# A two-layer decoder on eight cores: the filler products of the second self attention's rounds left out, and VectorE's lower halves of the head weights made one step later

## What was changed

The fills behind the scores and the turns of round 0, behind the scores of round 1 (two fills for each of four slots in each case) and behind the scores of rounds 2 to 7 (one fill for two of the slots) are left out. Of each head's preparation, VectorE makes the lower half at the next point of the order, together with the first third of the next head, and for the last head behind all points. TensorE and ScalarE keep their order of the preparation.

```diff
         FILL = {"x0_pause": 1, "oT1": 1, "ln3": 1, "normed": 2, "quant_x": 3, "quant_xT": 1, "qkv1": 1, "rope": 2, "low1": 3,
-                "qT1": 1, "kT1": 1, "kT1_pause": 4, ("a1", 0, "scores"): 2, ("a1", 0, "turn"): 2, ("a1", 1, "scores"): 2,
-                "quant_o": 3, "out_a1": 2}
+                "qT1": 1, "kT1": 1, "kT1_pause": 4, "quant_o": 3, "out_a1": 2}
         FILL_NORM = 6
         WARM, WARM_MORE = 11, 8
-        ROUND_FILL = {(("a1", r, "scores"), j) for r in range(2, H1 // HPB) for j in (0, HALF)}
...
                 front(j, stage)
-                fill(FILL.get(stage, 0) + ((stage, j) in ROUND_FILL))
+                fill(FILL.get(stage, 0))
                 if (stage, j) in PREPARE:
                     prepare_head(PREPARE[stage, j])
...
                 if (stage, j) == (ROUND_AT, 0):
                     round_weights()
-                if (stage, j) in PREPARE:
-                    prepare_head(PREPARE[stage, j])
+                if PREPARE.get((stage, j), 0) > 0:
+                    prepare_head(PREPARE[stage, j] - 1)
...
                 if (stage, j) == ("hid_a", SLOTS - 1):
                     ones_row(0)
+            prepare_head(3 * HX - 1)
             walk(ITEMS)
```

## The program it belongs to

```python
x = _layernorm(x + _L0_attn_ref(...))    # cumulative linear attention
x = _layernorm(x + _L0_xattn_ref(...))   # causal attention, 16 heads
x = _layernorm(x + _L0_ffn_ref(...))
x = _layernorm(x + _L1_attn_ref(...))    # here
x = _layernorm(x + _L1_xattn_ref(...))   # 16 heads over the 1444 keys
x = _layernorm(x + _L1_ffn_ref(...))

def _L1_attn_ref(x, w_norm, w_qkv, w_out):            # NH, NKV, HD = 32, 8, 8
    x_norm = x * rsqrt(mean(x * x) + EPS) * w_norm
    qkv = bit_linear(x_norm, w_qkv)                   # both sides rounded to a grid
    q, k = apply_rotary(q), apply_rotary(k)
    scores = einsum('bkgsd,bktd->bkgst', qg, k) / sqrt(HD)
    scores = where(causal, scores, -inf)
    out = einsum('bkgst,bktd->bkgsd', softmax(scores), v)
    return bit_linear(out, w_out)

def _L1_xattn_ref(hidden_q, kv_c, Wq, w_kc_q, w_kc_kv, W_qr, W_kr, Wo):
    q_big = einsum('bshk,hkq->bshq', (hidden_q @ Wq.T), w_kc_q)
    q_r = einsum('bshq,hqr->bhsr', q_big, W_qr)
    k_r = einsum('bld,hdr->bhlr', rope(kv_c), W_kr)
    attn = softmax(einsum('bhsr,bhlr->bhsl', q_r, k_r))
    ctx_c = einsum('bhsl,bld->bhsd', attn, rope(kv_c))
    return einsum('bhsd,hkd->bshk', ctx_c, w_kc_kv) @ Wo.T
```

## Where the time went without the edit

| what | us |
|---|---|
| median of 3 runs (lowest to highest) | 518.47 (517.35 to 576.94) |
| the profiled execution's own time | 517.58 |
| its span on the slowest core (core 1) | 515.8 |
| TensorE busy | 480.1 (93%) |
| VectorE busy | 343.5 (67%) |
| ScalarE busy | 228.1 (44%) |
| GpSimd busy | 286.8 (56%) |
| 360 products of the fills | 52.9 |

### Its profile

How to read it: one execution, slowest core, us unless ns; L and a number is a source line. 1 busy time by engine, 2 the same in 40 slices (tenths; PEclk the granted TensorE clock), 3 DMA queues, 4 the chain that set the end, 5 groups by cost and what they waited for, 6 DMA issues and landing times.

```text
span 515.8 us, 10819 instructions; the slowest of 8 cores (511.3 to 515.8 us)
## 1 busy us (share of the span) xinstructions
PE 480.1 (93%) x4180; PEld 334.6 (65%) x4180; DVE 343.5 (67%) x647; ACT 228.1 (44%) x630; POOL 286.8 (56%) x285
## 2 busy tenths in 40 slices
PE   8989899898899999888999999999999999999995
PEld 6866568876777777665556556765567655655574
DVE  1676767467437998788678877668856588676142
ACT  2623443124434566522555554536545355455411
POOL 9154511125157667320888997529866188687601
PEclk9999999999789999999999999999999999999999
DMA  7970000005412222300000000000000000000000
GB/s 205 287 181 1 1 1 1 1 2 159 148 37 72 72 74 72 119 1 1 2 1 11 6 1 1 1 11 15 0 1 3 5 20 1 0 2 1 2 1 17
DMA packets 13933, 19.88 MB, mean 39 GB/s; under 512 B 2571, under 2 KB 10024, under 8 KB 13882
## 3 DMA queue, kind: packets, MB, share of 16 engines
q1 hardware_dynamic: 13882, 19.18, 13.1%
HBM read 18.20 MB, written 0.41 MB: 36 GB/s over the span
## 4 chain that ended last, share of the span: by engine, by line
PE 69%; DVE 14%; ACT 7%; issue 4%; POOL 3%; DMA 2%; SPq 0%; ACTq 0%; POOLq 0%; DVEq 0%
PE psum L644 65%; DVE pmax L1501 4%; PE psum L748 2%; ACT prob_ring L1040 2%; POOL scores L1662 1%; DVE xf_tok L1268 1%; PE psum L690 1%; DMA prob_ring<-in_head_w 1%; DMA ident_sb<-in_ident 1%; ACT probsT L1040 1%; DVE stat L1260 1%; PE psum L841 1%; DVE kblock L1443 1%; ACT hid L1040 1%; ACT parts L1040 0%
## 5 line engine op out<-in xcount | busy, mean ns | idle before, releaser
L1040 ACT ACTIVATE prob_ring<-psum 120x400 f32<-120x400 f32 (+2 forms) x224 | 101.1, 466 | 137.0 <-PE psum L644 134.0
L1662 POOL TENSOR_TENSOR scores<-scores,prob_ring 120x800 f32<-120x800 f32 x63 | 119.3, 1893 | 19.3 <-ACT prob_ring L1040 13.5
L1501 DVE TENSOR_REDUCE pmax<-psum 100x2 f32<-100x960 f32 (+1 forms) x96 | 107.8, 1155 | 19.9 <-PE psum L644 19.7
L644 PE MATMUL psum<-prob_ring,ctx_tok 120*64 120x200 f32 (+1 forms) x768 | 75.6, 339 | 0.0
L644 PE MATMUL psum<-q_hl,hid 128*120 128x400 f16 (+1 forms) x192 | 69.7, 363 | 3.2 <-ACT q_hm L1040 1.1
L644 PEld LDWEIGHTS psum<-prob_ring,ctx_tok 120*64 120x64 f32 (+1 forms) x768 | 50.8, 136 | 18.6 <-issue 7.1
L644 PEld LDWEIGHTS psum<-q_hl,hid 128*120 128x120 f16 (+1 forms) x192 | 25.2, 131 | 42.9 <-issue 22.7
L644 PE MATMUL psum<-ones,ident_b 128*128 128x256 bf16 x360 | 52.9, 280 | 0.0
L644 PE MATMUL psum<-q_hm,kblock 65*121 65x400 f16 (+1 forms) x144 | 48.1, 334 | 0.0
L1662 POOL TENSOR_TENSOR scores<-prob_ring 121x800 f32<-121x800 f32 x16 | 30.1, 1882 | 24.6 <-ACT prob_ring L1040 24.2
L644 PE MATMUL psum<-hid,q_hl 64*100 64x480 f16 (+1 forms) x96 | 35.2, 392 | 5.9 <-DVE pmax L1501 2.6
(11 more groups left out here) (197 smaller groups left out, 915.5 us busy)
## 6 DMA issues: line engine op xcount, KB each, us to landing
prob_ring<-in_head_w SPq DMA_DIRECT2D x16, 288.0 KB, 2.8
f_W<-in_L_ffn_W SPq DMA_DIRECT2D x2, 1024.0 KB, 11.4
prob_ring<-in_head_w SPq DMA_DIRECT2D x16, 96.0 KB, 2.8
ctx_tok<-in_ctx SPq DMA_DIRECT2D x4, 360.0 KB
a_weights<-in_a_weights SPq DMA_DIRECT2D x2, 512.0 KB, 5.3
prob_ring<-in_head_w SPq DMA_DIRECT2D x16, 64.0 KB, 3.3
f_W<-in_L_ffn_w_gate SPq DMA_DIRECT2D x2, 512.0 KB, 4.5
a_weights<-in_L_ffn_w_up SPq DMA_DIRECT2D x2, 512.0 KB, 4.6
```

The source lines that it names most:

```text
L644: return nc.tensor.matmul(out, lhsT, rhs, start=start, stop=stop)
L1040: return nc.scalar.activation(out, in_, func, **kw)
L1501: V.tensor_reduce(pmax[:, heads:UH:UH // 2, piece:piece + 1], w[0:T, :, 0:chunk_at((piece + 1) * CPIECE) - chunk_at(piece * CPIECE)], AX.X ...
L1662: G.tensor_tensor(psums[0:K, :, :], old[0:K, :, :], prob[g % 4][0:K, :, :], ALU.add)\
```

## On the chip

New time over old: 0.9867, so faster.

The changed kernel takes 0.9867 of the time of before, 95% interval 0.982 to 0.991: about 6.9 us less of 520. The medians over all executions, 520.77 and 521.19 us, lie only 0.1% apart, because in 7 of the 12 executions of the changed kernel a core or a die ran at a lower clock, which the ratio leaves out. In the profiled execution this is core 7; core 1 stands for the others, and core 7 is read by itself further down.

The account below looks back on a forecast made before the run. The prediction took TensorE to set the pace in the second self attention's rounds, VectorE close behind. Of 5.0 and 2.5 us of fills it kept 3.5 and 1.0: 518.5 - 4.5 = 514.0 us, range 510.8 to 518.5.

Parts of the forecast that it names:

- What a fill costs: Second self attention's rounds: each two-product fill delays the next mask product by 0.21 us; 36 fills cost TensorE 7.5 us.
- How much of it comes back: Rounds of the second self attention: 3.5 of 5.0 us kept in rounds 0 and 1, 1.0 of 2.5 us later.
- The later lower halves: In the rounds, removing VectorE's wait for ScalarE (14.3 us in 6 waits) gives 0 to 0.5 us, none counted.
- The way to the other side: In the rounds without fills, TensorE's clock halves for 20 us, costing about 10 us: 524 us; slower by over 2%: 0.03.

## Afterwards

### Why the prediction was right

The forecast was 4.5 us less, with 510.8 to 518.5 us as the range; measured were about 6.9 us less, 511.6 us on the scale of the 518.5 that it began from. The main cause is the one named: the fills stood in TensorE's own stream while TensorE set the pace. With the 36 fills alone left out and everything else as before, the kernel took 0.9841 of the time, and the eight rounds took 58.6 us instead of 65.6 on the fastest core. With VectorE's later lower halves alone it took 0.9973, and the rounds stayed at 65.6 us.

**What a fill costs: right.** The prediction read 0.21 us for a fill of two products from the start of the fill to the start of the product behind it, not from the 0.38 us that the fill counts as busy. Three kernels with the later halves, on their fastest cores, give the price: 65.63 us for the rounds with all 36 fills, 60.77 with the 12 late ones, 58.77 with none. So the 24 early fills (rounds 0 and 1) cost 4.86 us, 0.20 each, and the 12 late ones (rounds 2 to 7) 2.0 us, 0.17 each. The Trainium skill, "Perfetto Trace Analysis", opens with the warning that matmul busy time is a bad metric for how close a kernel is to its limit, since matmuls are pipelined. The trace agrees: from the first to the ninth of the rounds' 32 mask products, with which the scores stages begin, TensorE was busy 97% of the time both before (17.79 of 18.30 us) and after (13.56 of 13.94 us), with 42 fewer products.

**How much of it comes back: too small.** The prediction kept 3.5 of 5.0 us in rounds 0 and 1, because part of the fills only covers the wait for the exponentials, and 1.0 of 2.5 us in rounds 2 to 7, because VectorE was busy 9.38 of 10 us. These two discounts were the mis-sized terms: the early fills gave 4.86 and the late ones 2.0 us, 6.9 where the prediction kept 4.5. VectorE was no limit. In the rounds no product of TensorE waited for VectorE by more than 0.15 us, on any core of any kernel. In the changed kernel, core 1, the longest waits of its products from 158 to 203 us, not its weight loads', are these:

```profile
PE psum L642 <- ACT kv L1038: 0.3, 1, 0.3
PE psum L642 <- POOL kblock L1575: 0.3, 1, 0.3
```

From the ninth mask product to the last VectorE's 39.78 us of busy time fit into 45.03 us as well as its 40.04 us fit into 48.60 before. Part of that busy time wasn't work either. Two products of equal size on VectorE in the changed kernel, the second started while GpSimd was in an instruction:

```profile
184.63 0.19 DVE L1295 TENSOR_TENSOR attn<-out_raw,rowsum 100x32 f32<-100x32 f32 x1
...
184.79 1.16 POOL L1628 TENSOR_TENSOR parts<-a_weights,parts 128x512 f16<-128x512 f32 x1
184.94 1.05 DVE L1295 TENSOR_TENSOR attn<-out_raw,rowsum 100x32 f32<-100x32 f32 x1
```

The first took 0.19 us; the second took 1.05 us and ended at 185.99, just behind GpSimd's end at 185.95. All 384 such products on the eight cores of the changed kernel show the same. The 214 that started outside any GpSimd instruction took 0.19 to 0.23 us each; of the 170 that started inside one, 42 took no more than 0.24 us and 128 longer, up to 1.12 us, and each of these ended 0.04 to 0.09 us behind GpSimd's end. The Trainium skill, "SBUF — State Buffer", in "SBUF: two separate sides", says that VectorE and GpSimd share a pair of ports as an exclusive lock, and that a VectorE operation with two SBUF inputs is blocked until the end of a GpSimd instruction that reads SBUF and started first. The trace agrees; no run here tried it alone.

**The later lower halves: near zero as forecast, but by luck, as a gain and a loss that cancel.** The prediction gave them 0 to 0.5 us and said that most of VectorE's wait for ScalarE lay where VectorE had nothing else to do. That holds in the rounds only. Ahead of the rounds the halves stood between VectorE's steps of the projections. On cores with the clock at 1.00 throughout, the path from the first projection to the first mask product fell from 27.4 to 26.0-26.3 us with the halves alone moved, a gain of 1.1 to 1.4 us. On the average of all cores the first mask product starts 2.5 us earlier, but that counts lower clocks too: on this path the clock fell on seven of eight cores before and on three of eight with the halves moved, and whether the move makes that rarer isn't shown. This gain was missed. Behind the rounds the change gives it back, 1.0 us at a full clock and 2.6 us where the clock falls, which was missed too. TensorE waits until the weights of all heads are stored before it goes on, and the last head's half now comes behind all that VectorE has to do up to there, two norms included. Before, core 1, TensorE's fills, VectorE's norm and the transposes that wait for it:

```profile
225.49 1.48 PE L644 MATMUL psum<-ones,ident_b 128*128 128x256 bf16 x12
...
227.38 0.38 DVE L1268 TENSOR_SCALAR xf_tok<-xf_tok,stat 100x256 f32<-100x256 f32 x1
227.81 0.39 PE L690 MATMUL psum<-ident_sb,xf_tok 100*128 100x100 f32 x2 [0.84 <-DVE xf_tok L1268]
```

The same after the change, core 1:

```profile
215.76 0.26 DVE L1424 SCALAR_TENSOR_TENSOR score_w<-psum,score_w 128x128 f16<-128x128 f32 x1
215.93 0.41 DVE L1266 TENSOR_SCALAR xf_tok<-xf_tok,stat 100x256 f32<-100x256 f32 x1
216.07 1.48 PE L642 MATMUL psum<-ones,ident_b 128*128 128x256 bf16 x12 [2.03 <-DVE score_w L1424]
217.39 0.34 PE L688 MATMUL psum<-ident_sb,xf_tok 100*128 100x100 f32 x2
```

Before, the 12 products of the fills ran while VectorE was at the norm, and the transposes began 0.05 us behind its end. Now they start only when the late half is made, and the transposes, ready to go at 216.34, come behind them at 217.39, 1.05 us behind the norm's end. On the two cores that kept their clock the stretch from the last scores to the first product of the next attention took 16.4 us (15.4 before). On the other five of the seven cores read the clock fell to its lower level after that gap, and the stretch took 18.0 to 18.1 us. With this one half put back at its old place, and all else as changed, the stretch took 15.7 us on average and the kernel 0.9798 of the time of before, the lowest ratio of all runs, though its interval (0.973 to 0.987) overlaps that of the changed kernel.

**The way to the other side: it happened, on one core, and whether the missing fills cause it stays open.** The prediction put 20 us of the rounds at the lower clock at about 10 us, and gave it little weight because a stretch with TensorE busy only 7.50 of 10 us had kept its clock. That stretch was poor support: the same core, before the change, had its clock at 0.50 soon after it, ahead of the rounds. (A line gives the stretch and its length, the busy us and instructions of TensorE, of its weight loads, of VectorE, ScalarE and GpSimd, then the granted clock, the DMA share and GB/s.)

```profile
120.00:130.00 10.00, 7.50 (x64) 5.83 (x65) 7.62 (x23) 4.55 (x16) 4.10 (x11) 1.00 0.50 150
...
135.00:145.24 10.24, 10.24 (x68) 7.78 (x67) 3.04 (x8) 2.72 (x6) 1.70 (x2) 0.50 0.35 101
```

In the changed kernel seven of eight cores kept 1.00 in all of the rounds. Core 7 lost it for 21.3 us of them:

```profile
166.19:179.84 13.65, 13.61 (x90) 11.01 (x88) 6.63 (x19) 6.08 (x19) 5.44 (x6) 0.50 0.23 68
207.15:214.75 7.60, 7.33 (x59) 5.41 (x60) 1.67 (x10) 3.00 (x11) 0.34 (x1) 0.50 0.27 93
```

From its ninth mask product to its last it took 57.5 us, against 46.1 on the average of the others, with 3.8 us of waits for DMA in it. So the price in the prediction was about right, and core 7 was the slowest core of that execution. With all 36 fills left out and the halves at their old places, one core of eight lost it too, for the last 6 us of its rounds:

```profile
205.36:211.37 6.01, 5.97 (x54) 4.78 (x55) 1.59 (x9) 3.01 (x11) 0.03 (x1) 0.50 0.28 99
```

In the profiles, of 24 cores without any fills in the rounds these two lost the clock in the rounds, and of 24 cores with all fills or with the 12 late ones none did. Two cores are too few to call the fills the cause. Behind the rounds, up to the first query product, no core of eight lost its clock before; four did with all fills in place and only the halves moved, so a fall there doesn't need the missing fills; three did with only the fills left out, and five with the fills left out and the last half at its old place, so it doesn't need the late half either. Without the late half it cost 0.2 to 0.4 us a core, but 1.3 us on the core whose clock had fallen in the rounds. With the late half it cost 1.65 us.

**What spreads the cores.** From the ninth mask product to the last the changed kernel took 44.8 us on core 4 and 48.0 us on core 2. Core 4 had no wait for the next heads' weights; core 2 had this one:

```profile
PE psum L642 <- DMA prob_ring<-in_head_w: 2.9, 3, 1.2
```

Such waits in the rounds sum to 5.3 us over the eight cores before, 3.8 with only the halves moved and 3.6 with the 12 late fills kept, and to 7.7 over seven cores (11.5 over all eight) of the changed kernel, 6.5 with only the fills left out and 7.2 in the changed kernel with the last half early. So with the fills gone TensorE meets these loads more often, in one profiled execution of each kernel. Since the time is that of the slowest core, part of the gain may go there; no run shows how much.

### What to carry to other kernels

Price filler work by the distance between the starts of the instructions around it, and if the engine that it stands on never waits, expect nearly all of it back; a high busy share of a second engine is no discount as long as the first has no wait for it in the trace. When a piece of work is moved later in an engine's order, look at the last one: it may land behind unrelated work, right ahead of a wait for all of them. Work that covers a wait has to stand ahead of it, as the fills behind the rounds did until they were held up themselves. And before filler work is taken out, look at every core's granted clock, not at one stretch of one core.

### What the runs showed of the hardware

A VectorE product of two SBUF operands of 100 x 32 took 0.19 to 0.23 us whenever it started outside a GpSimd instruction (214 cases), and up to 1.12 us when it started inside one, ending 0.04 to 0.09 us behind it (128 cases). A filler of two products of 128 x 256 in bf16 held up the next product by 0.17 to 0.22 us, though the profile counts it as busy for 0.38 us. After TensorE's wait of 2.0 us for the late half the granted clock fell to 0.50 on four of eight cores with all fills in place and stayed at 1.00 on the other four, with the same wait. With the half at its old place and the fills left out, it fell there on five of eight cores, and stayed at 1.00 on three.
